# Scores issued ahead of the turns, a dense router chain and row-tiled masks in an attention-plus-experts kernel

## The chip, the cores and the metric

The kernel runs on one core of one Trainium2 chip. That core has five engines with queues of their own: TensorE (PE, with its weight loads shown apart as PEld), VectorE (DVE), ScalarE (ACT), GpSimd (POOL) and SyncE (SP, which here only issues DMAs). The metric is the device time of one execution in microseconds, the median of three runs. The tables name lines of the kernel before as L713 and so on; the changed kernel has its own line numbers, and where a line of it is meant the text says so.

## What is computed

The input `x` is 8 sequences of 512 tokens of width 128. A layer norm gives `xn`; sliding-window attention and a top-2 mixture of experts both read it, and their results are added to `x` and `xn`.

```python
xn = layernorm(x)
Q, K, V = proj(xn)                        # 16 heads of width 8, biases
allowed = (col <= row) & (row - col < 32) # window of 32 keys
attn = softmax(where(allowed, Q @ K.T / sqrt(8), -inf)) @ V
a = attn @ Wo.T + bo
z = layernorm(xn) * gamma + beta
probs = softmax(z @ Wg.T + bg)            # 8 experts
tp, ti = top_k(probs, 2); tp = tp / (sum(tp) + 1e-8)
y = sum_k tp[k] * (W2[ti[k]] @ gelu(W1[ti[k]] @ z + b1) + b2)   # 128 -> 512 -> 128
out = x + (xn + y) + a
```

## The kernel before

Everything is fp32 but the masks and a few constants. A tile is 128 tokens, a batch is one sequence (4 tiles, 512 tokens). The program is written by hand, one instruction list for each engine; semaphores order them and no scheduler moves anything. It has four stages.

**Head (0 to 44 us).** x comes in four loads. DVE takes the statistics of batch 0, ACT the square root (`deviations`, L453), DVE the inverse root and the norm of batch 0 (`normalise_x`); the same again for all other tiles. ACT normalises the last two batches (L474). PE turns each normalised batch with four transposes (`turn_xn`, L834), ACT copies the result out of PSUM (`turned_xn`, L433), and PE computes router logits from it (`gates`, L841: weight loads of 128 columns, moving tiles of 8 columns). Batch 0 is projected to Q, K and V here already. POOL builds constants (masks, identity), spreads the queries over head slots (`queries`, L334) and scales rows for the router's later use (L361).

**Attention.** `sequence(b, ...)` runs once for each of 8 batches on PE, DVE and ACT, in four quads j of 128 queries. I write (b, j) for quad j of batch b. In a quad PE adds the mask to PSUM with two products of the identity by `maskS` (L891), then eight products of queries by keys over 64 rows each (`scores`, L896); DVE takes the maxima (L713), subtracts them for half of the columns (L718), ACT takes the exponentials (L484, L487), DVE transposes them (L723), and PE, two quads later, multiplies by the values (`weigh`, L915) and sums the denominators (L924). Two pairs of PSUM banks alternate between quads. Between these stand the projections of batch b+1 (L862 queries, L866 keys, L871 and L874 values), their copies on ACT (L438, L443, L451), DVE's reciprocals (L729), POOL's product with them (`normalise`, L367) and PE's output projection (`project_out`, L950 and L953).

**Router.** In batches 0 and 1 DVE also does the routing, one part behind each quad: `logits`, `first_choice`, `second_choice`, `choices` in batch 0, `choice_weights`, `expert_tiles`, `slot_bases`, `slots` in batch 1. When the slots are known, POOL scatters 64 row tiles to `slot_rows` by indirect DMA (L388), in groups that stand between its other work of the batches 1 to 7 (`SENT_AT`).

**Experts (214 to 358 us) and end.** 71 tiles of 128 slots go through the two expert layers (L1037 and L1046 on PE), their rows are scattered back, gathered, added and stored. The change does not touch it.

## Time and profile before

| | us |
|---|---|
| median of three runs | 386.2 (384.21 to 387.16) |
| profiled execution | 383.1 |
| span of its trace | 381.4 |
| busy PE, DVE, ACT, POOL | 300.1, 249.9, 252.8, 202.1 |
| granted PE clock, mean | 0.888 |

The span is what the trace covers; 1.7 us of the profiled execution lie outside it. The granted clock is 1.0 at 2.4 GHz and 0.5 at 1.2 GHz. In a timeline row the columns are start, length, engine, line, operation, output and inputs, shapes, count, and in brackets the engine's idle time before it and what ended that. PE counts one fp32 product of this kernel as two instructions, so eight products are "x16". A row of the windows has behind start and end the length, then busy time and count of PE, PEld, DVE, ACT and POOL, the granted clock, the DMA share and GB/s.

### The profile page before, as it was taken

To read this page: it belongs to the slowest core of one execution; us is meant where nothing else is said; L and a number is where in the kernel's file an instruction comes from. 1 tells how busy PE (TensorE), PEld (TensorE's weight loads), DVE (VectorE), ACT (ScalarE), POOL (GpSimd) and SP (SyncE) were. 2 spreads that over 40 slices of the span, in tenths; PEclk is the share of its full clock that TensorE was granted. 3 is DMA by queue.
4 is the path that set the end of the run, shared out by engine and by line. 5 is a ranking of instruction groups with operands and counts; after the bars stand their busy time and mean duration, and the time that the engine had idled before them with its cause. 6 is when DMAs were issued, how large, how long until landed. Compare 5 with 4: busy or idle time off the path is not lost.

```text
span 381.4 us, 10321 instructions
## 1 busy us (share of the span) xinstructions
PE 300.1 (79%) x3340; PEld 243.7 (64%) x3341; DVE 249.9 (66%) x481; ACT 252.8 (66%) x830; POOL 202.1 (53%) x271
## 2 busy tenths in 40 slices
PE   0759966877879797888677689999999999999300
PEld 0449743544555464555444679999999999999200
DVE  4980399999688979898976255454555555555064
ACT  6482348565687979788754257788887877878200
POOL 6619185212888675786737045544544545545332
PEclk9955596699899999999986699999999999999955
DMA  7489900003411110114401212222222222221197
GB/s 205 103 160 181 162 4 0 2 2 96 184 36 45 35 40 23 41 45 127 163 30 43 65 35 58 67 69 69 69 65 69 64 67 59 73 67 48 27 397 244
DMA packets 34885, 31.82 MB, mean 83 GB/s; under 512 B 4750, under 2 KB 31249, under 8 KB 34598
## 3 DMA queue, kind: packets, MB, share of 16 engines
q1 hardware_dynamic: 26310, 20.84, 22.5%
q0 software_dynamic: 4320, 8.47, 6.6%
q10 hardware_dynamic: 4224, 2.10, 1.8%
q8 instruction: 19, 0.31, 0.3%
q14 instruction: 12, 0.10, 0.1%
HBM read 16.03 MB, written 15.81 MB: 84 GB/s over the span
## 4 chain that ended last, share of the span: by engine, by line
PE 51%; DVE 19%; ACT 11%; POOL 6%; issue 6%; DMA 5%; SPq 0%; DVEq 0%; POOLq 0%; ACTq 0%
PE ps L1037 17%; PE ps L1046 16%; DVE negm L713 4%; POOL slot_rows L388 4%; PE ps L896 4%; ACT vbd L451 3%; ACT pexp L484 3%; DVE pT L723 3%; PE ps L841 3%; PE ps L1018 2%; DMA vbd<-expert_rows 2%; DVE ends_of_b L729 2%; PE ps L891 2%; PE ps L874 1%; PE ps L862 1%
## 5 line engine op out<-in xcount | busy, mean ns | idle before, releaser
L412 POOL DMA_INDIRECT expert_rows<-y,xg x71 | 69.3, 977 | 67.7 <-ACT y L535 65.9
L527 ACT ACTIVATE hT<-ps,w_now 128x128 f32<-128x128 f32 x284 | 81.2, 368 | 20.0 <-PE ps L1037 19.4
L484 ACT ACTIVATE pexp<-ps,negm 128x64 f32<-128x64 f32 x256 | 56.0, 330 | 40.3 <-DVE negm L713 40.1
L1037 PE MATMUL ps<-xgT,w_now 128*128 128x128 f32 x568 | 78.0, 281 | 2.1 <-issue 1.8
L1046 PE MATMUL ps<-w_sb,hT 128*128 x568 | 75.1, 275 | 0.5 <-DVE y_sum_b L790 0.5
L388 POOL DMA_INDIRECT slot_rows<-zrow,slot x64 | 62.3, 974 | 25.0 <-issue 17.0
L1037 PEld LDWEIGHTS ps<-xgT,w_now 128*128 128x128 f32 x568 | 70.5, 195 | 3.9 <-issue 2.0
L1046 PEld LDWEIGHTS ps<-w_sb,hT 128*128 128x128 f32 x568 | 69.1, 192 | 0.7 <-issue 0.7
L790 DVE TENSOR_TENSOR y_sum_b<-ps,b_all 128x128 f32<-128x128 f32 x71 | 20.7, 292 | 57.6 <-PE ps L1046 57.5
L713 DVE TENSOR_REDUCE negm<-ps 128x16 f32<-128x1024 f32 x32 | 38.5, 1205 | 30.2 <-PE ps L896 30.0
L896 PEld LDWEIGHTS ps<-kz,qbd 64*128 64x128 f32 x512 | 33.1, 198 | 15.0 <-issue 15.0
L769 DVE TENSOR_SCALAR xgT<-ps,cols 128x128 f32<-128x128 f32 x71 | 28.7, 405 | 19.3 <-PE ps L1018 10.0
L535 ACT ACTIVATE y<-y_sum_b,xg 128x128 f32<-128x128 f32 x71 | 28.5, 402 | 18.0 <-DVE y_sum_b L790 18.0
L723 DVE STREAM_TRANSPOSE pT<-pexp 128x1024 f32<-128x1024 f32 x32 | 39.4, 1233 | 0.0
L896 PE MATMUL ps<-kz,qbd 64*128 64x128 f32 x512 | 39.4, 296 | 0.0
L451 ACT ACTIVATE vbd<-ps 32x128 f32<-32x128 f32 x128 | 34.3, 268 | 4.8 <-PE ps L874 1.9
L915 PE MATMUL ps<-pT,vbd 128*32 128x64 f32 (+1 forms) x1024 | 22.7, 235 | 14.6 <-DVE pT L723 14.6
L334 POOL TENSOR_SCALAR qbd<-q_now,qmask 128x512 f32<-128x512 f32 x32 | 21.6, 687 | 21.5 <-ACT q_now L438 21.2
L783 DVE COPY w_now<-w_sb 128x516 f32 x71 | 30.9, 435 | 0.7 <-ACT hT L527 0.7
L915 PEld LDWEIGHTS ps<-pT,vbd 128*32 128x32 f32 x1024 | 17.7, 120 | 19.6 <-DVE pT L723 17.1
L367 POOL TENSOR_TENSOR ends_of_b<-ends_of_b 128x512 f32<-128x512 f32 x8 | 10.2, 1278 | 34.2 <-DVE ends_of_b L729 34.2
L729 DVE RECIPROCAL ends_of_b<-ps 128x256 f32<-128x256 f32 x16 | 27.5, 1721 | 0.2 <-DVE slot L706 0.2
(156 smaller groups left out, 387.3 us busy)
## 6 DMA issues: line engine op xcount, KB each, us to landing
slot_rows<-zeros SPq DMA_DIRECT2D x9, 520.0 KB, 12.3
xg<-slot_rows SPq DMA_DIRECT2D x71, 65.0 KB, 1.9
w_sb<-in_w SPq DMA_DIRECT2D x1, 2064.0 KB, 8.9
w_sb<-in_w SPq DMA_DIRECT2D x1, 2048.0 KB, 9.6
pT<-expert_rows SPq DMA_DIRECT2D x4, 512.0 KB, 5.2
vbd<-expert_rows SPq DMA_DIRECT2D x4, 512.0 KB, 8.2
out<-x_sb ACTq DMA_DIRECT2D x8, 256.0 KB, 4.9
expert_rows<-y,xg POOLq DMA_INDIRECT x71, 2.3
```

The costliest lines, as they stand in the source:

```text
L388: gp.indirect_dma_start(xg_dram, bass.IndirectOffsetOnAxis(ap=slot[:, c, t:t + 1], axis=0), zrow[:, t, :], None).then_inc(sent, 16)
L412: gp.indirect_dma_start(y_dram, bass.IndirectOffsetOnAxis(ap=xg[:, n, D + 1:D + 2].bitcast(I32), axis=0), y[:, n % YRING, :], None, bounds ...
L451: nc.scalar.activation(v_diag(u, n, c), v_part(n, c), ACT.Copy).then_inc(v_sb, 1)
L484: ins = nc.scalar.activation(pexp[:, s, 64 * c:64 * c + 64], ps[:, 2 + 2 * s, 64 * c:64 * c + 64], ACT.Exp, bias=negm[:, s, c:c + 1])
L527: nc.scalar.activation(hT[:, r % 2, c], ps[:, r % 2, P * c:P * (c + 1)], ACT.Gelu, bias=w1_now[:, r % 2, DF + c:DF + c + 1]).then_inc(hT_s ...
L713: nc.vector.tensor_reduce(negm[:, s], s_banks(j), AX.X, ALU.max, negate=True).then_inc(max_out, 1)
L723: nc.vector.transpose(pT_of_quad[:, j], pexp[:, j % 2]).then_inc(pT_sb, 1)
L729: nc.vector.reciprocal(rec[:, at], ps[:, 7, at]).then_inc(rec_sb, 1)
L896: ins = mm(ps[:, bank + t, P * n:P * (n + 1)], qbd[rows, u, blk].rearrange("p h q -> p (h q)"), kz[rows, u, :, QB * blk:QB * (blk + 2)], s ...
L915: mm(ps[QB * g:QB * (g + 1), 6, QB * m:QB * (m + wide)], vbd[:, u, m, g, :], probs, start=(m == 0), stop=(m == NQ - 1), skip_group_check=True)
L1037: ins = mm(ps[:, r % 2, P * c:P * (c + 1)], w1_now[:, r % 2, P * c:P * (c + 1)], xgT[:, r % 2, :], start=True, stop=True, skip_group_check ...
L1046: ins = mm(ps[:, 4 + before % 2, 0:D], hT[:, before % 2, c, :], w2_sb[:, bass.ds(e * FC + c, 1), :], start=(c == 0), stop=(c == FC - 1), s ...
```

## The change

Seven edits, all in the head and in attention. (1) PE issues the scores of quads (0, 0) and (0, 1) before it turns batches 1 to 7; the turns use banks 6 and 7 alternately instead of 2 to 5, and DVE and ACT find those two quads' scores early. (2) The order on ACT changes: the square root of all tiles comes before the first half of batch 0's values, and batch 1's copy before the second half. (3) The norms of 12 tiles (batches 5 to 7) go to POOL; before, ACT did 8 of them and DVE 4. (4) The router parts on DVE stand in three quads of batches 0 and 1 instead of seven, later in batch 0 and earlier in batch 1; the key projection of batch 1 and two small exponentials on ACT move with them. (5) The mask product uses 64-row tiles: a matrix `spread_q` with a 32-by-32 identity four times in each half takes the place of the 128-row identity. (6) ACT touches Sqrt before it clears `vbd`, and Gelu before the last `values_out`, so that the activation tables are loaded there. (7) POOL adds `xn` for the last two batches behind the queries of batch 2.

```diff
-        EARLY_B = 6
+        EARLY_B = 5
-        TURN_BANK = (2, 3, 4, 5, 2, 3, 4, 5)
+        TURN_BANK = (2, 6, 7, 6, 7, 6, 7, 6)
 # gpsimd
+            step(nc.gpsimd.memset(spread_q[:], 0.0))
+            for t in range(2):
+                rows = slice(64 * t, 64 * t + 32)
+                step(nc.gpsimd.affine_select(out=spread_q[rows].rearrange("p (c q) -> p c q", c=4),
...
+            gp.wait_ge(mean_ready, 1)
+            for t in range(EARLY, NT):
+                nc.gpsimd.tensor_scalar(xn[:, t, :], x_sb[:, t, :], rstd[:, 0, t:t + 1], offset[:, t:t + 1],
+                                        ALU.mult, ALU.add).then_inc(xn_late, 1)
             gp.wait_ge(z_scale, 1)
...
-            for b in range(B):
+            for b in range(6):
                 add_xn(b)
...
+                if b == 1:
+                    for late in range(6, B):
+                        add_xn(late)
 # scalar
+            act.wait_ge(ones, 1)
+            nc.scalar.activation(warmed[:, 0:1], one[:], ACT.Sqrt)
             nc.scalar.memzero(flat_vbd).then_inc(vbd_clear, 1)
...
             keys(0, 0, 7)
+            deviations(1, TB, NT)
             act.wait_ge(vbd_clear, 1)
             values(0, 0, range(2))
-            deviations(1, TB, NT)
+            turned_xn(1)
+            deviations(2, 0, NT)
             values(0, 0, range(2, 4))
-            deviations(2, 0, NT)
-            turned_xn(1)
-            act.wait_ge(mean_ready, 1)
-            for t in range(EARLY, NT):
-                nc.scalar.activation(xn[:, t, :], x_sb[:, t, :], ACT.Identity, bias=offset[:, t:t + 1],
-                                     scale=rstd[:, 0, t:t + 1]).then_inc(xn_late, 1)
...
-                    if j == 1 and first:
+                    if j == 3 and first:
                         act.wait_ge(lg_d, 1)
...
-                    if j == 3 and first:
+                    if j == 0 and second:
                         act.wait_ge(m2_ready, 1)
...
-                    if j == 2 and not last:
+                    if j == (3 if first else 2) and not last:
                         keys(b + 1, 1 - u)
...
+            nc.scalar.activation(warmed[:, 1:2], one[:], ACT.Gelu)
             values_out(B - 1)
 # vector
-            sequence(0, 0, True, False, ((logits,), (first_choice,), (second_choice,), (choices,)))
-            sequence(1, 1, False, True, ((choice_weights,), (expert_tiles,), (slot_bases,), (slots,)))
+            sequence(0, 0, True, False, ((), (), (logits, first_choice), (second_choice, choices)))
+            sequence(1, 1, False, True, ((choice_weights,), (expert_tiles, slot_bases, slots), (), ()))
 # tensor
-                wait(pe, xnT_sb, b - 3)
+                if b == 1:
+                    pe.wait_ge(q_out, 1)
+                if b == 2:
+                    pe.wait_ge(k_sb, 2)
+                if b >= 3:
+                    pe.wait_ge(xnT_sb, b - 1)
...
                 for t in range(2):
-                    mm(ps[:, bank + t, :], identb[:], maskS[:, first:first + 4], start=True, stop=False, skip_group_check=True)
+                    rows = slice(64 * t, 64 * t + 64)
+                    mm(ps[:, bank + t, :], spread_q[rows], maskS[rows, first:first + 4], start=True, stop=False, skip_group_check=True)
...
-                    scores(b, u, j)
+                    if not (first and j < 2):
+                        scores(b, u, j)
...
             gate_constants()
+            for j in range(2):
+                scores(0, 0, j)
             for b in range(1, B):
                 turn_xn(b)
```

On PE, the rows behind the logit constants of the head, before (`ident` by `xn` is a turn, `wGg` by `w_sb` a batch's gates, since the turned `xn` lies in the tensor named `w_sb`):

```order
L848 MATMUL ps<-wG,beta_all 128x8
L849 MATMUL ps<-b,ones_b 128x8
L834 MATMUL ps<-ident,xn 128x128 [waits xn_ready]
L834 MATMUL ps<-ident,xn 128x128 x3
L834 MATMUL ps<-ident,xn 128x128 [waits xn_ready]
L834 MATMUL ps<-ident,xn 128x128 x3
L841 MATMUL ps<-wGg,w_sb 128x8 [waits xnT_sb]
L841 MATMUL ps<-wGg,w_sb 128x8 x3
```

The same place in the changed kernel (L913 is the mask product, L918 the scores, L855 a turn, L862 the gates there):

```order
L869 MATMUL ps<-wG,beta_all 128x8
L870 MATMUL ps<-b,ones_b 128x8
L913 MATMUL ps<-maskS,spread_q 128x512 [waits k_sb,q_sb,pads,masks]
L913 MATMUL ps<-maskS,spread_q 128x512
L918 MATMUL ps<-kz,qbd 128x128 x8
L913 MATMUL ps<-maskS,spread_q 128x512 x2
L918 MATMUL ps<-kz,qbd 128x128 x8
L855 MATMUL ps<-ident,xn 128x128 [waits q_out,xn_ready]
L855 MATMUL ps<-ident,xn 128x128 x3
L855 MATMUL ps<-ident,xn 128x128 [waits k_sb,xn_ready]
L855 MATMUL ps<-ident,xn 128x128 x3
L862 MATMUL ps<-wGg,w_sb 128x8 [waits xnT_sb]
```

Both score groups now stand ahead of the first turn. On DVE, the end of the head's norms and the start of attention in the changed kernel:

```order
L579 TENSOR_TENSOR rstd<-lw 128x32 [waits dve]
L729 TENSOR_REDUCE negm<-ps 128x16 [waits s_ps]
L734 TENSOR_TENSOR pexp<-ps,negm 128x512 [waits max_out]
L729 TENSOR_REDUCE negm<-ps 128x16 [waits s_ps]
L734 TENSOR_TENSOR pexp<-ps,negm 128x512 [waits max_out]
L739 STREAM_TRANSPOSE pT<-pexp 128x1024 [waits p_sb]
L729 TENSOR_REDUCE negm<-ps 128x16 [waits p_sb,s_ps]
L734 TENSOR_TENSOR pexp<-ps,negm 128x512 [waits max_out]
L739 STREAM_TRANSPOSE pT<-pexp 128x1024 [waits p_sb]
L653 COPY logit<-ps 128x8 [waits z_scale,consts,gates_ready]
```

The first router row (L653) has moved from behind the first quad's subtraction to behind the third quad's transpose.

## Rows read from the trace of the kernel before

**Rows 1.** Windows of batches 0, 1, 2 and from (4, 2): start:end, length, busy times.

```profile
44.62:67.61 22.99, 15.43 (x189) 9.08 (x189) 22.37 (x27) 15.50 (x57) 13.46 (x12) 0.80 0.12 15
67.61:93.32 25.71, 21.56 (x262) 13.06 (x262) 24.09 (x36) 15.62 (x57) 4.96 (x6) 0.81 0.05 11
93.32:113.42 20.10, 14.99 (x227) 9.84 (x230) 15.73 (x16) 15.50 (x56) 16.33 (x19) 0.92 0.36 138
139.49:157.36 17.87, 15.43 (x262) 9.94 (x263) 15.84 (x15) 15.59 (x57) 11.83 (x15) 1.00 0.11 35
```

**Rows 2.** Timeline of ACT in the head.

```profile
5.72 1.28 ACT L455 ACT_TABLE_LOAD   x1
7.01 0.20 ACT L455 ACTIVATE lw<-lw 128x4 f32<-128x4 f32 x1
...
20.21 0.23 ACT L455 ACTIVATE lw<-lw 128x28 f32<-128x28 f32 x1
20.46 2.33 ACT L451 ACTIVATE vbd<-ps 32x128 f32<-32x128 f32 x8
...
38.52 0.60 ACT L433 ACTIVATE w_sb<-ps 128x512 f32<-128x512 f32 x1 [1.85 <-PE ps L834]
...
45.88 1.75 ACT L484 ACTIVATE pexp<-ps,negm 128x64 f32<-128x64 f32 x8 [5.46 <-DVE negm L713]
```

**Rows 3.** Timeline of DVE: second norm, router parts, first quads of batches.

```profile
18.47 0.18 DVE L575 TENSOR_SCALAR lw<-lw 128x28 f32<-128x28 f32 x1
...
46.49 0.16 DVE L637 COPY logit<-ps 128x8 f32<-128x8 f32 x1
...
48.51 1.22 DVE L713 TENSOR_REDUCE negm<-ps 128x16 f32<-128x1024 f32 x1
...
51.54 1.50 DVE L648 SCALAR_TENSOR_TENSOR w_sb<-w_sb,rev 128x256 f32<-128x256 f32 x1
...
55.88 1.22 DVE L713 TENSOR_REDUCE negm<-ps 128x16 f32<-128x1024 f32 x1
...
73.16 1.23 DVE L713 TENSOR_REDUCE negm<-ps 128x16 f32<-128x1024 f32 x1 [0.62 <-PE ps L896]
...
91.64 1.76 DVE L729 RECIPROCAL ends_of_b<-ps 128x256 f32<-128x256 f32 x1 [0.21 <-DVE slot L706]
```

**Rows 4.** Timeline of PE, head and batch 2.

```profile
18.74 0.17 PE L849 MATMUL ps<-b,ones_b 3*128 3x8 bf16 x1
22.95 1.11 PE L834 MATMUL ps<-ident,xn 128*128 128x128 f32 x4 [4.04 <-DVE xn L581]
...
35.83 1.71 PE L841 MATMUL ps<-wGg,w_sb 128*128 128x8 f32 x8
...
38.28 3.42 PE L841 MATMUL ps<-wGg,w_sb 128*128 128x8 f32 x16
41.55 1.01 PE L891 MATMUL ps<-maskS,identb 128*128 128x512 bf16 x2
...
44.51 2.07 PE L862 MATMUL ps<-w_sb,wA 128*128 128x512 f32 x2
...
99.55 1.88 PE L874 MATMUL ps<-wA,w_sb 128*128 128x128 f32 x8
```

**Rows 5.** Timeline of POOL.

```profile
28.90 11.12 POOL L361 TENSOR_SCALAR zrow<-xn,rstd 128x128 f32<-128x128 f32 x32 [8.27 <-DVE rstd L563]
...
92.42 1.19 POOL L388 DMA_INDIRECT slot_rows<-zrow,slot  x1 [7.35 <-DVEq L707]
...
108.97 1.28 POOL L367 TENSOR_TENSOR ends_of_b<-ends_of_b 128x512 f32<-128x512 f32 x1
```

**Rows 6.** Chain that ended last, pieces: start, length, what.

```profile
133.47 0.43 PE ps L891 x2
133.91 1.09 PE ps L896 x16
...
235.78 0.89 PE ps L1037 x8
```

More of the change, by code:

```diff
@@ L60, in attention_and_experts @@
         ident = sb("ident", [P, P])
-        identb = sb("identb", [P, P], BF16)
+        spread_q = sb("spread_q", [P, P], BF16)
+        one = sb("one", [P, 1])
+        warmed = sb("warmed", [P, 2])
         ones_b = sb("ones_b", [P, P], BF16)
@@ L141, in attention_and_experts @@
         pool = sem("pool")
+        ones = sem("ones")
         idents = sem("idents")
@@ L283, in step @@
                 gp.wait_ge(pool, steps[0])
+            nc.gpsimd.memset(one[:], 1.0).then_inc(ones, 1)
             step(nc.gpsimd.memset(ident[:], 0.0))
@@ L492, in values_out, with sequence @@
                 nc.scalar.activation(o_now, ps[:, 6, :], ACT.Copy).then_inc(o_out, 1)
-            def sequence(b, u, first, last):
+            def sequence(b, u, first, second, last):
                 for j in range(QUADS):
@@ L933, in weigh @@
                     wait(pe, o_out, b)
-                    if isinstance(b, int) and b == 0:
-                        pe.wait_ge(q_out, 1)
+                    if b == 0:
+                        pe.wait_ge(xnT_sb, B)
                 for m in range(4 * j - 1 if j > 0 else 0, 4 * j + 3):
@@ L939, in weigh @@
                     wait(pe, rec_sb, 2 * b)
-                    if isinstance(b, int) and b == 0:
-                        pe.wait_ge(k_sb, 2)
                     denominators(0).then_inc(den_ps, 1)
@@ L970, in sequence @@
                         project_v(b + 1)
-                    if j == 2 and not last:
+                    if j == (3 if first else 2) and not last:
                         if first:
```

14 lines of the change are left out of this document (8 added, 6 removed).

## The prediction

> **What bounds the kernel now.** I read the busy time by stretch first, then the chain that ended last, then the timelines of the engines in the order in which the chain passes them. By stretch [rows 1] a steady stretch of one batch (from quad (4, 2) to (5, 2)) takes 17.87 us and DVE is busy for 15.84 of them, ACT for 15.59, PE for 15.43: no engine is full, and the batch runs at the pace of a ring of waits. Batches 0 and 1, which carry the router, take 22.99 and 25.71 us with DVE busy for 22.37 and 24.09, so there DVE is the bound. Batch 2 takes 20.10 us although it has no router part. The head is bound by PE: from 22.95 to 41.55 PE turns seven batches and computes their gates at a granted clock of 1.2 GHz, and only then come the first scores [rows 4]. ACT has copied the last turned batch by 39.12 and could start exponentials after one table load of 1.28 us, but starts them at 45.88, having waited 5.46 us for the maxima [rows 2]. The experts start behind the last seven scatters and take the same time in both kernels, so whatever attention gains by its end moves the end.
>
> **The head.** (a) Table. Before the first Sqrt ACT clears `vbd`, then loads a table from 5.72, and Sqrt runs at 7.01 [rows 2]. With Sqrt touched ahead, the clearing reuses that table and ends at about 5.9 (0.2 for the small activation), so the first norm and all that hangs on it, up to PE's logit constants, moves by 1.1 us: they end at 17.8 instead of 18.91 [rows 4]. The whole step from the end of the clearing to Sqrt is 1.3 us in these rows. The Trainium skill (ScalarE: Activation LUTs, What ACT_TABLE_LOAD costs) gives about 2.66 us for a switch, 1283 ns of load and 1380 ns of drain; by it the step would save 2.5 us, but the trace shows only the load, and the row decides. The Gelu load brings nothing: ACT has idled before the first expert tile anyway, and the load that now stands ahead of the last `values_out` falls into a wait for PE.
>
> (b) Square roots. The variances of all other tiles are ready at 18.65 [rows 3], but ACT is in the values and takes Sqrt at 20.21 [rows 2]. Ahead of the values it runs at 18.65 - 1.1 = 17.6, 2.6 us earlier, and batch 1 can be turned from 20.3 instead of 22.95.
>
> (c) Scores ahead. Two score groups at 2.4 GHz cost 0.43 + 1.09 us and a small gap each [rows 6], 1.6 us. PE is free at 17.8 + 3.2 = 21.0, which is later than 20.3, so the first turn starts at 21.0. DVE does these maxima when its norms end, in a time in which it idled.
>
> (d) The turns. At 1.2 GHz: turn 1 ends at 22.1, its copy at 22.7. ACT then does a Sqrt (0.23) and eight values (2.33) before copy 2 [rows 2], which ends at 25.9; the gates of batch 2 wait for it. A pair of turn and gates repeats every 38.28 - 35.83 = 2.45 us [rows 4]: the gates of batch 6 start at 35.7. Copy 7 starts 0.24 later [rows 2, 4] and ends at 36.5; with the Exp table the first exponentials start at 37.8, 8.1 us earlier than at 45.88. PE ends its gates 3.27 after 35.7, at 39.0.
>
> (e) Norms on POOL: 12 tiles at 11.12/32 = 0.35 us [rows 5] are 4.2 us behind 20.9, done by about 25. The turn of batch 5 comes at about 30 and hides them; only above some 0.7 us a tile would they show. The scaled rows that follow (11.1 us) end before queries(1) at 41.7. ACT and DVE lose 8 and 4 tiles that nobody waited for.
>
> (f) To quad (0, 2). PE projects queries 1 (2.0 at 1.2 GHz, [rows 4]) to 41.0, ACT copies them by 41.7, PE projects values 1 (1.88 and some 0.4 for its bias, [rows 4]) to 44.0, and then come the scores: 1.6 us at 2.4 GHz, or 2.96 (41.55 to 44.51) at 1.2 [rows 4, 6]. Maxima (0, 2) start at 45.6 to 47.0; I take 46.3. Before, they started at 55.88 [rows 3].
>
> **Router batches.** Those 9.6 us are not gained, because before DVE had filled that time. From maxima (0, 2) to batch 2 DVE took 93.32 - 55.88 = 37.44 us, of which 0.83 idle [rows 1, 3]. The logits (48.51 - 46.49 = 2.0) and the first choice (55.88 - 51.54 = 4.3) [rows 3] now stand behind that point: 36.6 + 6.3 = 42.9 us of work. To it I add two waits. In quad (1, 0) the choice weights wait for an exponential that ACT now takes only after this quad's own exponentials (1.75, [rows 2]) and the queries; with the scores of (1, 1) behind it I take 1.5, between 0.6 (the idle time that stands there now, [rows 3]) and 2.5. Before (2, 0), in place of the two router parts which covered it, DVE has only one quad of about 4.0 (15.84/4, [rows 1]) to 4.7 with its reciprocal, while POOL's product (1.28, [rows 5]), the output projection (the shape of the value projection, 1.2 to 2.3) and the scores (1.6 to 2.96) follow each other: 4.1 to 6.5, so 0 to 2.5 us of wait; I take 1.8, since PE will have idled through a router block of some 7 us and two of three such breaks here leave it at 0.8 to 0.9 mean clock [rows 1]. Batch 2 then starts at 46.3 + 42.9 + 3.3 = 92.5 instead of 93.32: **0.8 us** gained.
>
> **Batch 2.** The slots were ready at 91.5 and the first scatter started at 92.42; eight rows, queries and three rows held POOL until its product at 108.97, which released the output projection ahead of batch 3 [rows 3, 5]. Now the slots come in quad (1, 1), some 10 us ahead of batch 2, and eight scatters of 1.27 us start behind POOL's product of batch 0, some 3 to 5 us earlier against the batch. I take a steady batch instead: 20.10 - 17.87 = **2.2 us** [rows 1].
>
> **Masks.** Per steady batch two mask pairs of 0.43 us stand on the ring [rows 6]. The eight score products over 64 rows take 1.09 for 16 instructions, 0.068 each; full-height ones of the same 128 columns 0.89 for 8, 0.111 each [rows 6]. So half-height products overlap here and take 0.61 of the time: 0.43 would become 0.26. Bounds are a gain of 0.21 (half) and a loss of 0.1 (a second weight load no longer hidden). I take 0.15, twice, for batches 2 to 6: **1.5 us**. The Trainium skill (TensorEngine Tiling (Array Packing), Key Properties) says that a change of tiling mode drains TensorE and that different tiles work in parallel. The number of changes stays, since it moves from behind the masks to ahead of them; with full overlap by the page the sum would be 2.1, and no row here shows what a drain costs.
>
> **Sum.** 0.8 + 2.2 + 1.5 = 4.5 us off the profiled 383.1, hence 378.6. That execution lies 3.1 below the median of 386.2; off the median it is **381.7 us**. Its own range is 379 to 384.5: 1.4 from the clock at (0, 2), 2 from the two waits, up to 2 from the masks.
>
> **Rivals.** *The clock stays at 2.4 GHz through the turns*, since dense scores now stand before them. Then a pair takes about half: the gates of batch 6 start at about 30.7 instead of 35.7, the gates, queries and values behind them halve too, and maxima (0, 2) start at 38.6: 7.7 us less, 374.0. Against it: from 22.95 to 41.55 this stream never brought the clock up [rows 4]. Whether it lets it fall from above no row shows. 0.19.
>
> *Nothing is left.* DVE's work is the same, and head gains turn into its waits: with the upper ends of both waits and of the clock (1 + 0.7 + 0.7), the masks serial and batch 2 half gained, the sum is near 0: 386. For it: DVE was over 94% busy in batches 0 and 1. 0.17.
>
> *Slower: PE comes cold out of each router block.* The blocks grow to 6.3, some 4 and some 7.5 us, in which PE and ACT run dry. At each of four joins, (0, 2), (1, 0), (1, 1) and (2, 0), DVE then waits for scores at 1.2 GHz (1.4 more), a projection (0.7 to 1.0 more) and what ACT releases: about 2 beyond my sum each, 8 us, and batch 2 stays at 20.10. That gives 381.7 + 8 + 2.2, near 391. It decides once DVE idles more than 8 us between maxima (0, 2) and batch 2. Against it: most of these joins have two PSUM bank pairs ahead of them, so scores lie ready. 0.12.
>
> **Numbers.** The forecast has 0.52. About 1% (3.9 us) is what a measurement of this kernel can tell from no change, and 382.3 is that border. Two thirds of the forecast's chance and the first rival lie below it: faster 0.54. The rest of the forecast and "nothing is left": same 0.34. Slower 0.12. The range, 373.5 to 387, takes in all but the slower rival and the lower part of the first.
>
> **What would show it.** Right: Sqrt at about 5.9 and 17.6; turns from 21 with a granted clock of 0.5; first exponentials near 38; maxima (0, 2) near 46; batch 2 starting near 92.5 and lasting under 18.3 us; mask pairs near 0.3. Wrong: exponentials near 33 (first rival); DVE idle over 8 us in batches 0 and 1 (slower); batch 2 still at 20 us, or steady batches still at 17.87, which takes a term each.

## The result

The changed kernel takes 375.8 us (median of 4 executions, 373.24 to 378.06) against 385.2 us for the kernel before (median of 4, 382.61 to 387.16); the ratio is 0.974, with a 95% interval of 0.969 to 0.980. It is faster, by about twice what was forecast: the sum had 4.5 us, the medians differ by 9.4. In the ratios here and below, executions over 1.5% above the fastest of the same kernel are left out (three of six in choice_spread, two in adds_early, one each in choice_early and copy2_first); the medians hold all. Executions of one kernel scatter by some 5 us, so the working is followed in the two profiled executions, which can be compared row by row: 383.1 us (span 381.4) before, 376.4 us (span 374.7) after, 6.7 us less.

One count given ahead has to be put right: as the diff shows, DVE's router parts stand in four quads of batches 0 and 1 where they stood in eight.

The windows of the changed kernel that answer to [rows 1]: from maxima (0, 2) to batch 2, batch 2, and a steady batch from (4, 0). Columns as in [rows 1]: start:end, length, busy time of PE, PEld, DVE, ACT and POOL, granted clock, DMA share, GB/s.

```profile
48.29:92.31 44.02, 26.49 (x374) 17.85 (x375) 39.32 (x57) 25.13 (x90) 16.18 (x16) 0.77 0.15 53
92.31:109.45 17.14, 14.48 (x282) 9.97 (x283) 15.72 (x15) 14.26 (x52) 13.15 (x15) 1.00 0.14 42
126.71:143.97 17.26, 14.27 (x270) 9.72 (x261) 15.78 (x17) 15.60 (x57) 12.73 (x15) 1.00 0.12 38
```

Batch 2 went from 20.10 to 17.14 us, a steady one from 17.87 to 17.26, with DVE as busy as before: what went are waits. ACT in the head, against [rows 2]:

```profile
17.59 0.23 ACT L472 ACTIVATE lw<-lw 128x28 f32<-128x28 f32 x1 [2.09 <-DVE lw L591]
...
24.60 2.33 ACT L468 ACTIVATE vbd<-ps 32x128 f32<-32x128 f32 x8
...
38.44 1.28 ACT L499 ACT_TABLE_LOAD   x1
39.73 1.75 ACT L499 ACTIVATE pexp<-ps,negm 128x64 f32<-128x64 f32 x8
```

The first exponentials start at 39.73 instead of 45.88, with no wait for the maxima. PE, against [rows 4]:

```profile
18.73 1.91 PE L918 MATMUL ps<-kz,qbd 64*128 64x128 f32 x16
...
27.60 1.88 PE L862 MATMUL ps<-wGg,w_sb 128*128 128x8 f32 x8 [1.54 <-ACT w_sb L450]
29.33 1.09 PE L855 MATMUL ps<-ident,xn 128*128 128x128 f32 x4
...
31.78 1.09 PE L855 MATMUL ps<-ident,xn 128*128 128x128 f32 x4
```

The early scores take 1.91 us a group, not the 1.09 of [rows 6], and the granted clock from 18.3 to 22.7 us is 0.50: they ran at 1.2 GHz. From 24 to 27 us it is 1.00, and from 28 on 0.50; a pair of turn and gates takes 31.78 - 29.33 = 2.45 us, as before. DVE and POOL, against [rows 3, 5]:

```profile
48.29 1.23 DVE L729 TENSOR_REDUCE negm<-ps 128x16 f32<-128x1024 f32 x1 [5.01 <-PE ps L918]
...
51.94 0.91 DVE L657 TENSOR_TENSOR w_sb<-w_sb,logit 128x256 f32<-128x256 f32 x1
...
54.28 0.42 DVE L664 SCALAR_TENSOR_TENSOR w_sb<-w_sb,rev 128x256 f32<-128x256 f32 x1
...
92.31 1.23 DVE L729 TENSOR_REDUCE negm<-ps 128x16 f32<-128x1024 f32 x1 [2.22 <-PE ps L918]
```

```profile
21.07 5.73 POOL L366 TENSOR_SCALAR xn<-x_sb,rstd,offset 128x128 f32<-128x128 f32 x12 [1.47 <-DVE offset L627]
...
46.38 7.59 POOL L386 TENSOR_TENSOR x_sb<-x_sb,xn 128x512 f32<-128x512 f32 x6
...
87.00 1.21 POOL L402 DMA_INDIRECT slot_rows<-zrow,slot  x1 [0.17 <-issue]
```

DVE waits 5.01 us for the scores of quad (0, 2), and from there to batch 2 it waits three times more, 0.92, 0.21 and 2.22 us. The first scatter starts 5.3 us ahead of batch 2, where it started 0.9 us ahead before. The chain that ended last, in the steady state, shows what the masks gave, against [rows 6]:

```profile
129.30 0.32 PE ps L913 x2
129.62 0.89 PE ps L918 x16
```

A group of masks and scores takes 1.21 us of the chain where it took 0.43 + 1.09 = 1.52. The 6.7 us by place: up to batch 2 1.0; batch 2 2.96; batches 3 to 6 0.21, 0.61, 0.63 and 0.62; batch 7, the experts and the end 0.7. The last is no gain that the change explains: from maxima (7, 0) to the end of the span the fourteen profiled kernels take 192.8 to 197.7 us with no order to it. So a difference of spans below about 5 us says little by itself, and the columns up to batch 2 and the lengths of batches say more.

### The profile page after: what moved, and what is told of

Its sections match the earlier page's. It is cut to its first block, busy times and chain, and to the rows that moved or that the text cites. A ratio compares the mean times of both kernels' runs of the same rounds, so it can differ in the third digit from the quotient of the medians.

```text
span 374.7 us, 10329 instructions
## 1 busy us (share of the span) xinstructions
PE 286.4 (76%) x3340; PEld 242.6 (65%) x3341; DVE 247.1 (66%) x477; ACT 248.5 (66%) x823; POOL 207.4 (55%) x286
## 4 chain that ended last, share of the span: by engine, by line
PE 55%; DVE 18%; ACT 11%; DMA 6%; issue 5%; POOL 2%; SPq 1%; DVEq 0%; ACTq 0%; POOLq 0%
PE ps L1060 17%; PE ps L1069 16%; PE ps L918 4%; DVE negm L729 4%; ACT pexp L499 4%; ACT vbd L468 4%; DVE pT L739 3%; PE ps L862 3%; PE ps L895 2%; DVE ends_of_b L745 2%; PE ps L1041 2%; PE ps L946 2%; DMA vbd<-expert_rows 2%; PE ps L883 2%; ACT kz L460 2%
## 5 line engine op out<-in xcount | busy, mean ns | idle before, releaser
L402 POOL DMA_INDIRECT slot_rows<-zrow,slot x64 | 62.3, 974 | 17.8 <-issue 17.2
L918 PEld LDWEIGHTS ps<-kz,qbd 64*128 64x128 f32 x512 | 39.0, 214 | 1.3
L918 PE MATMUL ps<-kz,qbd 64*128 64x128 f32 x512 | 38.4, 296 | 0.0
L937 PE MATMUL ps<-pT,vbd 128*32 128x64 f32 (+1 forms) x1024 | 21.7, 228 | 20.1 <-DVE pT L739 16.1
L937 PEld LDWEIGHTS ps<-pT,vbd 128*32 128x32 f32 x1024 | 16.9, 114 | 25.2 <-DVE pT L739 18.5
```

The costliest lines, as they stand in the source:

```text
L402: gp.indirect_dma_start(xg_dram, bass.IndirectOffsetOnAxis(ap=slot[:, c, t:t + 1], axis=0), zrow[:, t, :], None).then_inc(sent, 16)
L918: ins = mm(ps[:, bank + t, P * n:P * (n + 1)], qbd[rows, u, blk].rearrange("p h q -> p (h q)"), kz[rows, u, :, QB * blk:QB * (blk + 2)], s ...
L937: mm(ps[QB * g:QB * (g + 1), 6, QB * m:QB * (m + wide)], vbd[:, u, m, g, :], probs, start=(m == 0), stop=(m == NQ - 1), skip_group_check=True)
```

## The experiments

The table sets the runs side by side; all times but the median and the ratio (to the kernel before, on the same chip, with its interval) are of the profiled execution.

| kernel | median | ratio | span | first exp. | maxima (0, 2) | batch 2 |
|---|---|---|---|---|---|---|
| before | 385.2 | | 381.4 | 45.88 | 55.88 | 93.32 |
| changed | 375.8 | 0.974 [0.969, 0.980] | 374.7 | 39.73 | 48.29 | 92.31 |
| masks_back | 380.6 | 0.989 [0.986, 0.991] | 379.3 | 40.15 | 49.36 | 94.10 |
| masks_alone | 382.7 | 0.993 [0.990, 0.996] | 382.0 | 44.31 | 54.30 | 91.79 |
| choice_early | 371.7 | 0.965 [0.962, 0.968] | 365.2 | 37.38 | 46.43 | 84.45 |
| slots_late | 380.0 | 0.984 [0.979, 0.988] | 378.4 | 39.84 | 48.18 | 91.14 |
| copy2_first | 375.1 | 0.971 [0.965, 0.977] | 373.1 | 36.67 | 45.53 | 89.25 |
| scores_back | 378.5 | 0.983 [0.978, 0.987] | 376.7 | 42.06 | 47.70 | 93.09 |
| no_additions | 381.3 | 0.991 [0.987, 0.994] | 380.1 | 45.76 | 53.20 | 89.66 |
| adds_early | 372.7 | 0.969 [0.964, 0.975] | 366.9 | 38.18 | 47.24 | 84.25 |
| spread_values | 373.0 | 0.968 [0.963, 0.973] | 369.9 | 34.74 | 43.07 | 86.07 |
| choice_spread | 371.9 | 0.955 [0.948, 0.963] | 364.3 | 35.25 | 44.30 | 82.45 |
| norms_back | 381.4 | 0.987 [0.982, 0.992] | 380.1 | 44.99 | 53.54 | 97.96 |
| dense_turns | 373.6 | 0.968 [0.963, 0.974] | 374.3 | 35.21 | 51.58 | 90.77 |

**masks_back**: the changed kernel with the masks over the full height.

```diff
-    mm(ps[:, bank + t, :], spread_q[rows], maskS[rows, first:first + 4], ...)
+    mm(ps[:, bank + t, :], identb[:], maskS[:, first:first + 4], ...)
```

> The changed kernel with the mask products over 128 rows again (identity by mask); all else as changed. Theory A (row tiles overlap, and two pairs a batch stand on the ring): in the changed kernel a quad's masks and scores take 1.28 us from start to start of what follows (111.98 to 113.26) against 1.69 before (133.31 to 135.00), and a batch 17.25 against 17.87. So steady batches go back to 17.8 to 17.9, and with five batches of 0.62, batch 2 included, plus the passages at 1.2 GHz the span grows by 3.1 to 4.5 us over the changed kernel; ratio to before 0.984 to 0.988. Theory B (masks hidden, the shorter batches come from elsewhere, for instance from scatters that lie otherwise): steady batches stay at 17.25 and the ratio within 0.003 of 0.974.

Steady batches went back to 17.85 us and batch 2 to 17.46; the span is 4.6 us longer and the ratio goes from 0.974 to 0.989. The masks are worth 0.6 us a steady batch. Of the 4.6 us, 1.8 lie before batch 2 and 1.1 of them are there at maxima (0, 2). How much of this part is the masks' isn't shown: they make the two early groups 1.3 us longer (5.65 for 4.38 us), but the head ran 1.4 us later ahead of them, and the clock then stayed up for longer in the turns.

**masks_alone**: the kernel before with the row-tiled masks and nothing else (the same two lines the other way).

> The kernel before with the row-tiled mask products as its only edit. Theory A: batches 3 to 5 take 17.25 instead of 17.5 to 17.9, and the span falls by 2.5 to 4 us (ratio 0.990 to 0.993); batch 2 keeps most of its excess (about 19.5), as POOL's scatters still hold the product of batch 1. Theory B: no difference beyond 0.3%. A third outcome, batch 2 at 17.3 with the masks alone, would say that the excess of batch 2 was TensorE and not POOL.

Batches 3 to 5 took 17.15 to 17.23 us, so the masks account for the whole gain of a steady batch by themselves. But batch 2 grew to 21.93, where 19.5 was expected: DVE waits 1.50 us in it for POOL's product and 3.17 for the scores at its end, and PE's granted clock was 0.81. This gives back 1.8 of what the other batches gained. The span is 0.6 us longer and not 2.5 to 4 shorter, since the stretch behind maxima (7, 0) is 2.6 us longer here, in the scatter named above; the ratio of 0.993 is at the edge of what was expected.

**choice_early**: the changed kernel with DVE's logits and first choice one quad earlier.

```diff
-    sequence(0, 0, True, False, ((), (), (logits, first_choice), (second_choice, choices)))
+    sequence(0, 0, True, False, ((), (logits, first_choice), (), (second_choice, choices)))
```

> The changed kernel with logits and first choice one quad earlier, behind quad (0, 1); second choice and choices stay at (0, 3). In the changed kernel DVE idles 5.0 us (43.28 to 48.29) before the maxima of (0, 2), while the gates are done at 41.0. Theory C (DVE's work binds batches 0 and 1, and the head's gain was lost in that wait): the 4.7 us of the two parts fall into it, batch 2 starts 3 to 4.7 us earlier (87.6 to 89.3) and the ratio to before falls from 0.974 to 0.962 to 0.966. Rival D (batches 0 and 1 run at the pace of the ring over PE and ACT): batch 2 starts less than 1 us earlier, and DVE idles at the next quads instead.

```profile
41.01 0.42 DVE L654 TENSOR_TENSOR w_sb<-ps,rstd 128x256 f32<-128x256 f32 x1
41.47 0.87 DVE L657 TENSOR_TENSOR w_sb<-w_sb,logit 128x256 f32<-128x256 f32 x1
...
45.02 1.38 DVE L668 SCALAR_TENSOR_TENSOR w_sb<-w_sb 128x256 f32<-128x256 f32 x1
46.43 1.23 DVE L729 TENSOR_REDUCE negm<-ps 128x16 f32<-128x1024 f32 x1
```

The 5.6 us of router work fill the wait of 5.01 us and a little more, and maxima (0, 2) start with no wait. Batch 2 starts 7.9 us earlier, more than the 3 to 4.7 expected. 1.9 of them are there at maxima (0, 2), and aren't the edit's: the clock came up earlier in this head (1.00 from 22 to 28 us), so that the exponentials started 2.4 us earlier. 4.8 are the router work that no longer stands behind that point, and 1.2 a shorter wait ahead of batch 2 (1.01 for 2.22). Theory C holds: what bounds the changed kernel before batch 2 is DVE's work and where DVE waits. The spans differ by 9.5 us, the medians by 4.0, so this execution flatters the edit.

**slots_late**: the changed kernel with the router parts of batch 1 spread as before.

```diff
-    sequence(1, 1, False, True, ((choice_weights,), (expert_tiles, slot_bases, slots), (), ()))
+    sequence(1, 1, False, True, ((choice_weights,), (expert_tiles,), (slot_bases,), (slots,)))
```

> The changed kernel with the router parts of batch 1 spread over its four quads as before, so that slots are known about 10 us later, just before batch 2. Theory E (batch 2's excess of 2.3 us beyond the masks was POOL, whose eight scatters, queries and three scatters held the product of batch 1): batch 2 goes back to 19 to 20 us from 17.14. The start of batch 2 may move earlier by up to 2.2 us (the wait for its scores), since DVE again has cover there; the span is then 0 to 2.5 us longer, ratio 0.974 to 0.981. Rival F (the excess was TensorE's clock in that batch): batch 2 stays near 17.2 with its granted clock at 1.0.

```profile
106.82 1.29 POOL L381 TENSOR_TENSOR ends_of_b<-ends_of_b 128x512 f32<-128x512 f32 x1
```

Batch 2 is 21.43 us long again. In the four traces with late slots it takes 20.09 to 21.93 us, in the ten with early ones 17.14 to 17.56, so its gain goes with the slots' place. DVE's long waits in batch 2 and at its end show two parts. Before the change:

```profile
103.00 1.23 DVE L713 TENSOR_REDUCE negm<-ps 128x16 f32<-128x1024 f32 x1 [3.20 <-PE ps L896]
...
113.42 1.23 DVE L713 TENSOR_REDUCE negm<-ps 128x16 f32<-128x1024 f32 x1 [1.07 <-PE ps L896]
```

In slots_late:

```profile
100.74 1.23 DVE L729 TENSOR_REDUCE negm<-ps 128x16 f32<-128x1024 f32 x1 [3.11 <-PE ps L918]
...
112.57 1.23 DVE L729 TENSOR_REDUCE negm<-ps 128x16 f32<-128x1024 f32 x1 [2.48 <-PE ps L918]
```

In the changed kernel, which doesn't wait at the end of batch 2:

```profile
100.19 1.23 DVE L729 TENSOR_REDUCE negm<-ps 128x16 f32<-128x1024 f32 x1 [1.32 <-PE ps L918]
```

The wait at the end is theory E: eight scatters from 90.25 on hold POOL's product until 106.82, and PE stands 1.65 us for it. The wait at quad (2, 2) isn't POOL's: PE works up to those scores without a pause, with a granted clock of 0.50 from 95 to 97 us here, 0.67 and 0.50 in the two windows from 97 to 101 before the change, and 1.00 in the changed kernel. So rival F is right in part: of the 2.96 us between before and changed, 3.20 - 1.32 = 1.9 went at quad (2, 2), 0.3 of them by the masks and the rest with the clock, and 1.07 with POOL's product. Why the clock follows the slots' place isn't shown. In masks_alone it was up at quad (2, 2), the wait there was 1.32 with late slots too, and POOL's product cost more behind it. Early slots also cost something: batch 2 starts 1.2 us later in the changed kernel than here, since nothing covers its wait of 2.22 us. The span is 3.7 us longer, for the 0 to 2.5 expected.

**scores_back**: the scores of quads (0, 0) and (0, 1) behind the turns again.

```diff
-    if not (first and j < 2):
-        scores(b, u, j)
+    scores(b, u, j)
...
-    for j in range(2):
-        scores(0, 0, j)
```

> The changed kernel with the scores of quads (0, 0) and (0, 1) behind the turns again; all else as changed. Theory D (only the place of quad (0, 2) counts, since DVE starts with maxima of quads 0 and 1 long before ACT can take an exponential): the scores delay the query and value projections and the scores of quad (0, 2) by their own length, 2.6 to 3.0 us at 1.2 GHz, while the turns start 2.4 to 3 us earlier, since PE is free earlier and waits only for the norms (20.3). So maxima (0, 2) come 0 to 1 us later than 48.3 and the first exponentials, at most a maxima and a subtraction behind the scores, near 40: the span 374.5 to 376. The rival, that the early scores are what gains the 6.7 us: the span goes to 379 or more, with maxima (0, 2) at 51 or later.

```profile
42.06 1.75 ACT L499 ACTIVATE pexp<-ps,negm 128x64 f32<-128x64 f32 x8 [4.84 <-DVE negm L729]
```

The exponentials wait 4.84 us for the maxima again and start 2.3 us later, and still maxima (0, 2) start at 47.70, 0.6 us earlier than in the changed kernel: as theory D has it, the early scores don't bring that point forward. Batch 2 starts 0.8 us later; two router operations that were slower (1.56 and 1.37 us for 0.91 and 0.42) are more than that. The other 1.2 us of the span lie behind maxima (7, 0), in the scatter named above. The span is 0.7 us above what theory D gave and 2.3 below the rival's bound. The medians differ by 2.7 us and the intervals of the ratios just meet, so the early scores may be worth some 3 us that this trace doesn't place; the main source they aren't. One thing they do is seen in PE's rows. Here a pair of turn and gates takes 2.45 us throughout, at a granted clock of 0.50 from 20 to 38 us, as before the change. In the ten traces with the scores ahead of the turns the gates of batch 1 ran at 2.4 GHz (0.96 to 1.06 us), between 23.6 and 27.8 us.

**norms_back**: the 12 late norms on ACT (8) and DVE (4) again.

```diff
-        EARLY_B = 5
+        EARLY_B = 6
...
-            gp.wait_ge(mean_ready, 1)
-            for t in range(EARLY, NT):
-                nc.gpsimd.tensor_scalar(xn[:, t, :], x_sb[:, t, :], rstd[:, 0, t:t + 1], offset[:, t:t + 1],
-                                        ALU.mult, ALU.add).then_inc(xn_late, 1)
...
+            act.wait_ge(mean_ready, 1)
+            for t in range(EARLY, NT):
+                nc.scalar.activation(xn[:, t, :], x_sb[:, t, :], ACT.Identity, bias=offset[:, t:t + 1],
+                                     scale=rstd[:, 0, t:t + 1]).then_inc(xn_late, 1)
```

> The changed kernel with the norms of its last 12 tiles where they were: four on DVE (1.1 us) and eight on ACT, behind the values of batch 0 and ahead of copy 2. Theory: ACT's eight norms, 8 x 0.35 to 0.4 = 2.8 to 3.2 us, delay copy 2, which the turn stream waits for, so first exponentials come at 42.5 instead of 39.7, maxima (0, 2) at 51 instead of 48.3, batch 2 at 95 instead of 92.3; POOL starts its scaled rows 5.7 us earlier, which nobody waits for. Span 377 to 378 by that. Rival (the norms on POOL bring nothing, since POOL's 0.48 us a tile only replace ACT's): the span stays within 0.5 us of 374.7.

```profile
29.00 3.19 ACT L489 ACTIVATE xn<-x_sb,offset,rstd 128x128 f32<-128x128 f32 x8
```

```profile
32.86 1.88 PE L862 MATMUL ps<-wGg,w_sb 128*128 128x8 f32 x8 [4.75 <-ACT w_sb L446]
```

ACT's norms hold back copy 2, and PE stands for 4.75 us where it stood for 1.54: 3.2 us, as expected. The exponentials start 5.3 us later, and not 3.2, because in this execution the head ran 2.1 us later ahead of all that the edit touches (the first turn at 24.77 against 22.71; a bias came 0.5 us later from memory, and the products behind it ran at half speed). The span is 5.4 us longer and the median 5.6. So taking the norms off ACT is worth some 3 us by the trace and up to 5.6 by the medians, a part of the size of the masks' (4.8 by the medians) and the slots' (4.2). It is worth that only in the new order: before the change PE went on with the next turn in a free bank while ACT did its norms, and stood for next to nothing.

**copy2_first** and **spread_values** ask what rival 1 of the prediction asked: whether the clock can stay up in the turns. The first moves one copy:

```diff
+            turned_xn(2)
             deviations(2, 0, NT)
             values(0, 0, range(2, 4))
-            for b in range(2, B):
+            for b in range(3, B):
```

> The changed kernel with one step moved: ACT copies the turned batch 2 before the last square root and the last eight values, not behind them. In the changed kernel's trace the turn stream starts at 1.2 GHz, comes up to 2.4 GHz at about 23.9, PE then stands for 1.1 to 1.5 us because copy 2 is behind 2.55 us of ACT's work, and from 28 on the granted clock is 0.5 to the end of the turns. Theory F (the break takes the clock away): without it the turns stay at 2.4 GHz, a pair of turn and gates takes some 1.3 instead of 2.45 us, the first exponentials start near 34 instead of 39.7, maxima (0, 2) near 42 instead of 48.3; of these 6 us DVE can use the 5 us of wait and what stands ahead of it, batch 2 starts at 86 to 88. Theory G (the turn stream itself brings the clock down, whatever stands before it): the clock falls within a few us of coming up all the same; only the break goes, at most 1.5 us: first exponentials 38 to 38.5, batch 2 starts near 91, the span 373 to 374. I hold G likelier, since two traces showed the stream fall from 2.4 GHz while PE was busy for the whole of the stretch.

```profile
28.01 1.06 PE L863 MATMUL ps<-wGg,w_sb 128*128 128x8 f32 x8 [0.75 <-ACT w_sb L450]
...
29.61 1.72 PE L863 MATMUL ps<-wGg,w_sb 128*128 128x8 f32 x8
```

Gates at 2.4 GHz take 1.06, at 1.2 GHz 1.72: the clock falls at about 29.3. The exponentials start at 36.67, between what theory F (34) and theory G (38 to 38.5) gave. The second takes the rest of the pauses away:

```diff
+            turned_xn(2)
             deviations(2, 0, NT)
-            values(0, 0, range(2, 4))
-            for b in range(2, B):
+            for b in range(3, B):
                 turned_xn(b)
+                if b < 7:
+                    value_pair(2 + (b - 3) // 2, 2 * ((b - 3) % 2))
```

> The changed kernel, in which ACT copies turned batches 1 and 2 at once, and then takes the last eight values two at a time, one pair behind each of copies 3 to 6, so that PE waits for no copy in the turns (in the kernel with copy 2 alone moved a wait of 0.75 us stayed, and the clock fell at 29.3, 1 us behind it). Theory F (a pause takes the clock away): the turns run at 2.4 GHz to the end once the clock is up, a pair of turn and gates takes 1.3 us instead of 2.45, the first exponentials start at 33 to 34, maxima (0, 2) near 41.5, and the span falls to 370 or less. Theory G (this stream of transposes and 8-column products does not hold the clock): the clock falls at 26 to 30 all the same, with PE busy throughout; the first exponentials start at 35.5 to 36.5 and the span is 371.5 to 373.5. I hold G likelier (0.65): in the kernel with the old masks the stream was busy for the whole of 30 to 31.8 at 2.4 GHz and fell.

```profile
30.59 0.63 PE L861 MATMUL ps<-ident,xn 128*128 128x128 f32 x4
31.06 0.96 PE L868 MATMUL ps<-wGg,w_sb 128*128 128x8 f32 x8
31.87 0.92 PE L861 MATMUL ps<-ident,xn 128*128 128x128 f32 x4
32.59 3.42 PE L868 MATMUL ps<-wGg,w_sb 128*128 128x8 f32 x16
```

From 25.8 to 31.9 this stream has no pause, a pair takes 31.87 - 30.59 = 1.28 us, and still the clock falls at about 32. So a pause isn't needed for the clock to fall, and theory F is out as the whole cause. The gain is there nevertheless, since more pairs passed at 2.4 GHz: exponentials at 34.74, 5.0 us before the changed kernel's, and a span of 369.9, which is what theory F had given (370 or less) and not theory G (371.5 to 373.5).

**no_additions**: the kernel before without POOL's additions.

```diff
-            for b in range(B):
-                add_xn(b)
...
-                v.wait_ge(x_plus, b + 1)
```

> The kernel before the change, without POOL's addition of xn to x, which it leaves out of the result, and without the wait for it. Theory H (DVE's two-operand operations are slowed by POOL's work at the same time): in batch 0 the four router operations of 1.37 to 1.50 us and the one of 0.92 us take 0.42 us each, as they do in the changed kernel while POOL stands, 4 to 4.5 us less DVE work in batch 0; part of it shows as an earlier batch 1 (65 instead of 67.6) and batch 2 starts near 90 instead of 93.3. Rival (the operations are slow by their operands or by PE and ACT beside them): their durations stay and batch 2 starts at 93.

```profile
51.41 0.38 DVE L646 SCALAR_TENSOR_TENSOR w_sb<-w_sb,rev 128x256 f32<-128x256 f32 x1
...
52.74 0.42 DVE L650 SCALAR_TENSOR_TENSOR w_sb<-w_sb 128x256 f32<-128x256 f32 x1
53.20 1.23 DVE L711 TENSOR_REDUCE negm<-ps 128x16 f32<-128x1024 f32 x1
```

With POOL still, the operations of 1.50, 0.92 and 1.37 us take 0.38 to 0.42; batch 0 is 19.48 us long instead of 22.99, and batch 2 starts 3.7 us earlier; the span is only 1.3 us shorter, since batch 3 takes 19.08 instead of 17.47 and the stretch behind maxima (7, 0) 1.2 more. Theory H holds: in [rows 3] the 4.3 us of the first choice are 2.5 us of lock-out. The same operation that takes 1.50 there takes 0.42 in the changed kernel at 54.28, just behind POOL's last addition (53.97).

**adds_early**: choice_early, with three of the six additions ahead of POOL's queries.

```diff
+            for b in range(3):
+                add_xn(b)
             queries(1, 1)
-            for b in range(6):
+            for b in range(3, 6):
```

> The changed kernel with the logits and the first choice ahead of quad (0, 2), where DVE waited, and three of POOL's six additions ahead of the queries of batch 1 instead of behind them (POOL stands from 38 to 43 there). By theory H the two or three slow router operations in the additions' time (0.87, 0.80, 1.38 us) come to 0.42 each unless they meet the queries, which stay where they are; the later ones (1.28 us in quad (0, 3)) drop too: 1 to 2 us less DVE work. The queries are not delayed by more than 0.3 us. Expected span 0.5 to 1.5 us below the same kernel without the move (365.2), the clock in the turns being as it was there. Rival: the additions in the turns' time only move the collision, span unchanged.

Nothing came of it: the three slow operations are as slow (0.87, 0.80, 1.38 us). The first two meet POOL's queries (42.17 to 45.44), the third the additions that follow them. The operation of 1.28 us in quad (0, 3) stayed too; it takes 1.27 us with POOL idle as well, in no_additions, so it was never slowed. The span is 366.9, the ratio the same within its interval. The rival held: the additions that moved weren't the ones in DVE's way.

**choice_spread**: choice_early and spread_values together.

> The candidate for the fastest: the values spread as in the kernel above, and the logits and the first choice taken in DVE's wait ahead of quad (0, 2). By theory C (that wait is filled with 5.4 us of router work) and with first exponentials 2 to 4 us earlier than the changed kernel's 39.7, batch 2 starts at 82 to 84.5 and the span is 362 to 365, against 365.2 for the early choice alone, where the turns ran at 2.4 GHz for longer than in the changed kernel. Rival: what starts earlier waits for the queries of batch 1 (POOL's 2.7 us behind PE's projection) and the span stays at 365 to 367.

Its profiled execution is the shortest of all (span 364.3, batch 2 at 82.45), but its median of 371.9 equals choice_early's 371.7: its six executions lie at 366.0, 366.4, 371.1 and 372.7 to 374.3. Both beat the changed kernel's 375.8. What parts the executions isn't shown, and whether the two edits together beat the early choice alone stays open.

**dense_turns**: choice_spread with two more products of 512 columns in each of turns 2 to 7, whose results nobody reads.

```diff
+                if b >= 2:
+                    for _ in range(2):
+                        mm(ps[:, TURN_BANK[b], :], ones_b[:], maskS[:, 0:4], start=True, stop=True, ...)
                 for j in range(TB):
```

> The kernel with spread values and the early choice, with two more products in each of turns 2 to 7: 512 columns of bf16 into the bank that the transposes then overwrite (their values go nowhere, so nothing of the computation changes). Without them the turns' products were at 1.2 GHz again from 30 or 32 to the end of the turns, in a stream without a pause. Theory G2 (a stream denser in columns keeps the clock up): each filler costs 0.21 us at 2.4 GHz (0.43 a turn, 2.6 in all), but the late turns take 1.7 instead of 2.45 us and the last gates and the query projection half of 3.42 and 2.05; the first exponentials then start at 33 to 34.5 instead of 35.2, and the span is 362.5 to 364 against 364.3. Rival (the clock falls whatever the stream is): the fillers cost 2.6 us at 2.4 GHz and up to 3.7 with the later ones at 1.2, all of it on the path to the first exponentials: they start at 38 or later and the span is 367 or more.

```profile
32.66 0.60 PE L864 MATMUL ps<-ident,xn 128*128 128x128 f32 x4
33.10 1.91 PE L871 MATMUL ps<-wGg,w_sb 128*128 128x8 f32 x16
34.86 1.10 PE L892 MATMUL ps<-w_sb,wA 128*128 128x512 f32 x2
```

The last gates take 1.91 instead of 3.42 us and the projection 1.10 instead of 2.06: the clock stayed up to the end of the turns (1.00 in all windows from 26 to 36 us). This is one trace of each kernel, but with the same stream without the added products the clock had fallen at about 30 us in choice_spread and 32 in spread_values. A pair now takes 1.68 us, and the exponentials start at 35.21 for 35.25 without the added products. So G2 was right on the clock and wrong on the gain, and the rival (38 or later) was wrong on both. The span of this execution is 10 us longer, for another reason; it is the slowest of six, and the medians differ by 1.7 only (373.6 for 371.9):

```profile
39.30 9.50 DVE L663 TENSOR_TENSOR w_sb<-w_sb,logit 128x256 f32<-128x256 f32 x1
```

```profile
38.45 2.73 POOL L344 TENSOR_SCALAR qbd<-q_now,qmask 128x512 f32<-128x512 f32 x4
41.11 7.41 POOL L386 TENSOR_TENSOR x_sb<-x_sb,xn 128x512 f32<-128x512 f32 x6
```

One DVE operation with two inputs in SBUF, 0.42 us long when alone, lasts 9.50 us: from the second of POOL's four queries to 0.3 us behind the last of its six additions (48.5). In choice_spread the same operation took 0.87, and there POOL was slowed too: its four queries took 3.26 us for 2.73 here, its six additions 7.84 for 7.41. The Trainium skill (SBUF — State Buffer, SBUF: two separate sides) says that such an operation and a GpSimd operation that reads SBUF share one pair of ports as an exclusive lock, which the one that starts first holds for the whole instruction. The rows fit a lock, since in each either DVE or POOL loses time. The 9.50 us go further: DVE didn't get its turn between nine POOL instructions one after another. Why it did in choice_spread isn't shown.

## Why the prediction came out as it did

**The forecast was faster, and it is; the size was 4.5 us for 6.7 in the profiled executions and 9.4 in the medians.** The measured 375.8 us lie inside the whole range (373.5 to 387) and below the forecast's own (379 to 384.5). By term, the sum had 0.8, 2.2 and 1.5 us; the traces show 1.0 up to batch 2, 2.6 in batch 2, 2.4 for the masks in batches 2 to 6, and 0.7 behind them that isn't the change's.

*(a), (b) Table and square roots*: Sqrt at 5.91 and 17.59 for 5.9 and 17.6. PE's logit constants end at 18.39 for 17.8, so only half of the 1.1 us arrived there: the gates ahead of them started 1.0 us earlier, but took 1.26 us for 0.96, and the constants 0.57 for 0.37, at a granted clock of 0.54 from 17 to 18 us. Moving the load was worth 1.1 us at Sqrt, as forecast.

*(c) Early scores*: mis-sized. They were priced at 2.4 GHz (3.2 us from 17.8) and took 4.4 us (18.33 to 22.71) at 1.2 GHz. The turns start 1.7 us later than the 21.0 forecast.

*(d) Turns*: 2.45 us a pair, as forecast; exponentials at 39.73 for 37.8, most of it the delay of (c).

*(e) Norms on POOL*: 0.48 us a tile for 0.35, hidden as forecast. The forecast also has it that nobody waited for ACT's eight. That is true of the order before; in the new one PE would have waited 3.2 us more for them (norms_back).

*(f)* Maxima (0, 2) at 48.29 for 46.3, outside the 45.6 to 47.0 given. From the exponentials to that point it was 8.56 us for 8.5.

*DVE's work to batch 2*: 42.9 forecast, 44.02 - 3.35 = 40.67 measured. The step that failed was to take 4.3 us for the first choice as its price wherever it stands; 2.5 us of it were POOL's additions in its way. Two more slow operations (1.38 and 1.37 us) fell to 0.42 as well, and against that five others were slowed by POOL's additions and queries in their new places, by about 2 us in all (two of 0.42 took 0.91 and 0.92). *The waits*: 0.92 + 0.21 + 2.22 = 3.35 for 3.3. So batch 2 starts at 92.31 for 92.5, right to 0.2 us because two errors of 2 us cancelled.

*Batch 2*: its gain of 2.96 us stands against 2.2 for the slots and 0.3 for the masks. masks_back gives the parts, 20.10 - 17.46 = 2.64 without the masks and 0.32 with them. The forecast laid the whole excess on POOL, whose scatters held back its product. That mechanism gave 1.07 us; the other 1.9, the masks' 0.3 among them, went at quad (2, 2), where PE ran at 1.2 GHz before and at 2.4 GHz after (slots_late). That the term came out near its size is partly luck.

*Masks*: mis-sized, and outside the bounds given. 0.15 us a pair was taken, 0.21 the upper bound; the chain shows 0.31. The chain puts 0.43 - 0.32 = 0.11 of it on the pair and 1.09 - 0.89 = 0.20 on the scores, but it counts a row only from the end of the one ahead, and the rows overlap. The starts say more. The values, a mask pair and scores, both at a granted clock of 1.00, before and after the change:

```profile
118.88 1.16 PE L874 MATMUL ps<-wA,w_sb 128*128 128x128 f32 x8
119.88 0.59 PE L891 MATMUL ps<-maskS,identb 128*128 128x512 bf16 x2
120.40 1.16 PE L896 MATMUL ps<-kz,qbd 64*128 64x128 f32 x16
```

```profile
97.76 1.16 PE L895 MATMUL ps<-wA,w_sb 128*128 128x128 f32 x8
98.85 0.39 PE L913 MATMUL ps<-maskS,spread_q 64*128 64x512 bf16 x2
99.08 1.05 PE L918 MATMUL ps<-kz,qbd 64*128 64x128 f32 x16
```

From the masks' start to the scores' it is 0.23 us for 0.52, and from the values' start to the masks' 1.09 for 1.00. The scores themselves take 1.05 for 1.16. So 0.29 went behind the masks' start, 0.09 came back ahead of them, and 0.11 went in the scores: 0.31. The first two together are 0.20, nearly the forecast's upper bound (half of 0.43), so the two half-height products overlap almost wholly; the 0.11 in the scores is what no term had. The rule of the Trainium skill (TensorEngine Tiling (Array Packing), Key Properties) that a change of tiling mode drains the engine was put aside because the number of changes stays. The 0.09 that appears ahead of the masks, where the change of height now stands, fits this; no run took it apart, and what makes the scores shorter isn't shown.

*Rival 1*, the clock held in the turns: not to their end. It was right that the scores ahead of the turns bring the clock up, which it did from 24 to 27 us and which it doesn't do without them (scores_back). Then it fell, and even without pauses it fell; with two more products in each pair it stayed up (dense_turns). *Nothing is left*: no; its support, DVE over 94% busy in batches 0 and 1, is 97% and 93.7% by [rows 1]. *Slower*: DVE idled 3.35 us between maxima (0, 2) and batch 2, not 8 (its sum of 381.7 + 8 + 2.2 is 391.9, not 391). One piece of it was real: the output projection and the scores ahead of batch 2 ran at 1.2 GHz, in the wait of 2.22:

```profile
87.94 2.08 PE L973 MATMUL ps<-wA,ends_of_b 128*128 128x128 f32 x8
...
90.34 1.92 PE L918 MATMUL ps<-kz,qbd 64*128 64x128 f32 x16
```

Open stays why the medians differ by 9.4 us and the profiled executions by 6.7. The scatter of one kernel is of that size, and only one execution of each has a trace. Two sources differ between traces in places that no edit touches: the head (2.1 us in norms_back) and the lock-out (0.87, 2.55 and 9.50 us for one operation in choice_spread, spread_values and dense_turns).

## What to carry to other kernels

Before a step of the trace is priced for a new place, ask why it took what it took there: an operation three times as long as its neighbours of the same shape and types is perhaps waiting for something, and the row doesn't say for what. Work that is moved is worth what stands idle at its new place, so fill the wait that the move opens (here 5 us, found by reading the changed kernel's own trace). What a small step costs on an engine where rows overlap is read from the starts of the steps around it: the masks gave 0.20 us by themselves and 0.11 in the scores behind them, while the chain's pieces show it the other way round. And when a batch is longer than its neighbours, each of its waits needs its own cause: batch 2 had one for POOL and a longer one for PE at half clock.

## What the runs showed of the hardware

- The lock-out between POOL and DVE: a DVE operation with two SBUF inputs takes 0.42 us alone, 0.80 to 2.55 under POOL's queries or additions, and 9.50 once; some stayed at 0.42 there too. Reductions, and operations with an input in PSUM, beside them stayed at 0.42. An operation with one SBUF input isn't always spared: L691 of the changed kernel took 0.63 us beside POOL's queries (68.81) for 0.18 before.
- The granted clock of a window can read 1.00 while products run at half speed. In spread_values the window of 20 to 22 us and a group of scores that begins in it read

```profile
20.00:22.00 2.00, 2.00 (x20) 1.89 (x18) 1.93 (x11) 0.10 (x1) 0.83 (x2) 1.00 0.64 180
```

```profile
20.05 1.91 PE L924 MATMUL ps<-kz,qbd 64*128 64x128 f32 x16
```

  and 1.91 us is what the same 16 products take at a granted 0.50 in the changed kernel. Where the two disagree, the text goes by the durations.
- The clock fell in a stream in which PE was busy without a pause (transposes and products of 8 columns), and stayed up when two products of 512 columns were added to each pair.
